# A shared expert's low weight halves split by column chunk inside the token loop, and the routing steps regrouped

## The chip, the cores and the metric

One core of one Trainium2 chip runs the whole kernel. The time is the device time of one execution in microseconds; before the change it is 683.79 us, the median of three executions (683.35, 683.79 and 685.95).

## What is computed

A transformer block with adaptive layer norm over 2 x 1024 tokens of width 512. Cut to what matters:

```python
mod = (silu(c) @ wmod)                        # scales, shifts and gates sa, ca, ga, sb, cb, gb
h = layernorm(x) * (1 + ca) + sa
x = x + ga * attn(h)                          # norm, K V Q, rotary, A = sum of cosines, Y = (A*Q) @ W_out + X
h = layernorm(x) * (1 + cb) + sb
scores = softmax(h @ gate_w)                  # 8 experts, the best 2 of each token
g = silu(h @ w_gate[e]) * (h @ w_up[e])       # 8 experts of hidden size 352
routed = sum over the 2 chosen e of score * (g @ w_down[e])
shared = (silu(h @ sw_gate) * (h @ sw_up)) @ sw_down    # one shared expert, hidden size 704
x = x + gb * (routed + shared)
```

Everything is float32 at the outside. Inside, TensorE multiplies rounded operands, so each operand is kept as a high half (rounded) and a low half (what rounding left), and a product is three matmuls: high by high, high by low, low by high.

## The kernel before, in words

The program is written per engine, and each engine runs its list strictly in that order; engines meet only at semaphores. There are 16 tiles of 128 tokens (`NT`), in 4 groups of 4 (`NG`, `GT`). D = 512 is 4 chunks of 128 (`DC`). The shared expert's 704 hidden units are 6 chunks (`NS`), five of 128 and one of 64, whose gate and up columns lie side by side.

**The shared expert's weights** arrive in `sgraw` [128, 4, 1408] (k chunk, then 704 gate and 704 up columns). ScalarE writes the high halves to `sgu[:, 0]` (`shared_in_hi`), one k chunk of 1408 columns at a time, and VectorE the low halves to `sgu[:, 1]` (`shared_in_lo`, L1083), also one k chunk at a time: four instructions, placed among the attention's last weight steps. TensorE waits for all four before its first gate and up product.

**The attention's last weights.** For two batches, VectorE and ScalarE scale the query weights by the attention's result (`swq`, L1208 and L783), TensorE multiplies them by W_out (`m_matmul`), VectorE scales the first batch's result out of PSUM (`m_block`, L1266) and splits it (`m_block_lo`, L1271). The second batch's product on TensorE waits for banks that `m_block` empties. Then VectorE forms bias rows (`y_bias`), `bc_g`, and, after ScalarE has rounded it, `bh` (L1297). When `bc_g` is there, SyncE reads `bc_s` back from memory (L430).

**The token loop** (`for t in range(NT)` on every engine). TensorE: `y_matmul(t)` (12 products and one for the bias), the logits of a group now and then, `transposes2(t - 2)`, and at t = 6, 9, 12 and 14 one chunk of the shared expert's gate and up for group 0 (`Y_CHUNKS`, `shared_gate_up`), then chunks 4 and 5 behind the loop. VectorE at t: `second_rows(t)` (L1314, then statistics), `residual_part(t + 1)` (L1304), `tokens2_lo(t - 2)` (L1333), at t = 6 eight instructions on the second batch's weights (L1276, L1281), `ffn_rows(t)` (L1326, L1328), and in some t the product and low half of a chunk (L1341, L1349). GpSimd takes one power per tile, ScalarE two evacuations and one scaling per tile.

**Behind the loop** the shared expert runs over the four groups: `shared_gate_up(g)`, `shared_down(g)` on TensorE. VectorE has `s_mul_of` (L1341) and `s_lo_of` (L1349) for each chunk; in `shared(1)` the routing is laid between them: behind the chunk m = 2 `slot_counts` and `expert_order`, behind m = 3 `slot_entries` and `row_ranks`, behind m = 4 `row_entries`, and behind the last chunk `slots` and `entry_experts`. All of them are chains of small instructions, each waiting for the one before it (`link`). `shared_down(1)` on TensorE needs the low half of every chunk of group 1 (`pe.wait_ge(s_lo, NS * g + m + 1)`), and for its fourth tile the row that `shared_rows` has written for its first tile (`s_row`). Then come one-hot rows (L1399 to L1403, used at L2004), the table of slots, and the routed experts in pairs to the end.

Of the kernel before, what the change touches and what calls it, by code (L numbers as in the profile page):

```python
# [23 lines left out]
P = 128  # L24
B, S, D = 2, 1024, 512
T = B * S
NT = T // P
# [4 lines left out]
DC = D // P  # L32
# [30 lines left out]
Y_CHUNKS = {6: 0, 9: 1, 12: 2, 14: 3}  # L63

# [7 lines left out]
def build(nc, X, W_in, b_in, W_out, b_out, gamma, beta, gate_w, w_gate, w_up, w_down,  # L72
# [10 lines left out]
    with ctx:  # L83
# [987 lines left out]
        def _(dve):  # L1071
# [8 lines left out]
            def shared_in_lo(k):  # L1080

                dve.wait_ge(sg_hi, k + 1)
                dve.tensor_tensor(sgu[:, 1, k, :], sgraw[:, k, :], sgu[:, 0, k, :].bitcast(F32), ALU.subtract)\  # L1083
                    .then_inc(sg_lo, 1)
# [174 lines left out]
            for k in range(DC):  # L1259
                scaled_q_lo(1, k)  # L1260
                if k in (1, 2):
                    shared_in_lo(k - 1)
# [95 lines left out]
            shared_in_lo(2)  # L1358
# [10 lines left out]
            shared_in_lo(3)  # L1369
# [4 lines left out]
            for t in range(NT):  # L1374
# [14 lines left out]
                if t in Y_CHUNKS:  # L1389
                    s_mul_of(0, Y_CHUNKS[t])  # L1390

# [14 lines left out]
            def shared(g):  # L1406
                for m in range((DC, 2, 0, 0)[g], NS):
# [7 lines left out]
                    if g == 1 and m < NS - 1:  # L1415
                        if m == 2:
                            slot_counts()
                            expert_order()
                        elif m == 3:
                            slot_entries()  # L1420
                            row_ranks()
                        else:
                            row_entries()
# [9 lines left out]
                if g == 1:  # L1433
                    slots()
                    entry_experts()
# [61 lines left out]
            def expert_order():  # L1497

                count = upto[:, 1, NT - 1, :]
# [11 lines left out]

            def slot_entries():

                count, more, first = upto[:, 1, NT - 1, :], extra[:, 0, :], extra[:, 3, :]
                key, lower, place = order[:, 0, :], order[:, 2, :], order[:, 3, :]
# [10 lines left out]
                assert was == 1  # L1526
                until = extra[:, was, :]
                link(dve.tensor_tensor(first, until, more, ALU.subtract))
                link(dve.tensor_tensor(first, first, place, ALU.subtract))

            def entry_experts():

                key, place, until = order[:, 0, :], order[:, 3, :], extra[:, 1, :]
# [3 lines left out]
                link(dve.tensor_scalar_add(extra[:, 2, :], until, -float(E)))  # L1537
                link(dve.tensor_tensor(held[:, :, :], iota8[:, 0:E, :], extra[:, 2, :].unsqueeze(2).to_broadcast([P, E, E]),
# [15 lines left out]
            def gathered(of, to):  # L1554
# [677 lines left out]
```

## Time and profile before

| | |
|---|---|
| median of three executions | 683.79 us |
| the profiled execution's own time | 685.95 us |
| its span, first to last instruction | 684.2 us |
| TensorE matmul / weight load busy | 649.6 us (95%) / 532.7 us (78%) |
| VectorE busy | 493.1 us (72%), 1084 instructions |
| ScalarE / GpSimd busy | 269.3 us (39%) / 166.9 us (24%) |
| granted TensorE clock, mean | 0.989 of full |

Busy is the time in which an instruction of the engine was under way. Matmuls are pipelined: one is shown as 0.39 us while the next begins 0.23 us after it, so a share of 95% says that TensorE hardly ever stands still, not that it is at its peak. In the timeline a row is start, duration, engine, line, operation, what it writes and reads, and in brackets the idle time before it and what ended that.

### The profile page before, as it was taken

To read this page: it belongs to the slowest core of one execution; us is meant where nothing else is said; L and a number is where in the kernel's file an instruction comes from. 1 tells how busy PE (TensorE), PEld (TensorE's weight loads), DVE (VectorE), ACT (ScalarE), POOL (GpSimd) and SP (SyncE) were. 2 spreads that over 40 slices of the span, in tenths; PEclk is the share of its full clock that TensorE was granted. 3 is DMA by queue.
4 is the path that set the end of the run, shared out by engine and by line. 5 is a ranking of instruction groups with operands and counts; after the bars stand their busy time and mean duration, and the time that the engine had idled before them with its cause. 6 is when DMAs were issued, how large, how long until landed. Compare 5 with 4: busy or idle time off the path is not lost.

```text
span 684.2 us, 10560 instructions
## 1 busy us (share of the span) xinstructions
PE 649.6 (95%) x3666; PEld 532.7 (78%) x3666; DVE 493.1 (72%) x1084; ACT 269.3 (39%) x525; POOL 166.9 (24%) x211
## 2 busy tenths in 40 slices
PE   7799999999898999999989999998999999999995
PEld 3477677777666787788778788787989899898894
DVE  4887789833899997557886783567678696786953
ACT  3455354533353432422101301444447364464531
POOL 1232233310012111100000003221555445453133
PEclk9999999999999999999999999999999999999998
DMA  9913130105045452413032044244767666676144
GB/s 332 385 38 108 28 98 32 35 12 170 22 144 173 138 194 78 153 47 109 0 124 84 1 149 136 89 152 160 122 165 184 115 195 120 164 185 114 44 63 61
DMA packets 41151, 80.80 MB, mean 118 GB/s; under 512 B 5019, under 2 KB 13229, under 8 KB 40566
## 3 DMA queue, kind: packets, MB, share of 16 engines
q1 hardware_dynamic: 33382, 62.06, 27.5%
q0 software_dynamic: 7728, 18.22, 14.5%
q8 instruction: 23, 0.38, 0.2%
q14 instruction: 18, 0.15, 0.1%
HBM read 58.88 MB, written 22.56 MB: 119 GB/s over the span
## 4 chain that ended last, share of the span: by engine, by line
PE 37%; DVE 19%; issue 8%; ACT 5%; DMA 3%; POOL 1%; another core or an unknown queue 0%; POOLq 0%; SPq 0%; ACTq 0%; DVEq 0%
PE bank L1772 10%; PE bank L1774 10%; PE bank L1773 10%; PE bank L2068 2%; DVE gtR L1681 1%; DVE gsel L1649 1%; DVE ht L1637 1%; DMA sdraw<-in_L_ffn_sw_down 1%; DVE rows L1314 1%; ACT ht L962 1%; DVE st L1098 1%; DVE hx L1326 1%; ACT gsel L979 1%; DMA bc_s<-mod_d 1%; DMA out_rows<-xrow 1%
## 5 line engine op out<-in xcount | busy, mean ns | idle before, releaser
L666 POOL DMA_INDIRECT out_rows<-y,si x35 | 54.8, 1565 | 80.6 <-DVE y L1701 72.8
L1772 PE MATMUL bank<-ht,ew 128*128 128x256 f32 (+1 forms) x256 | 74.2, 290 | 0.0
L1773 PE MATMUL bank<-ht,ew 128*128 128x256 f32 (+1 forms) x256 | 73.1, 285 | 0.0
L1774 PE MATMUL bank<-ht,ew 128*128 128x256 f32 (+1 forms) x256 | 73.0, 285 | 0.0
L1772 PE MATMUL bank<-xt,sgu 128*128 128x512 f32 x176 | 69.5, 395 | 2.5 <-DVE xt L1333 2.0
L1774 PE MATMUL bank<-xt,sgu 128*128 128x512 f32 x176 | 68.6, 390 | 0.0
L1773 PE MATMUL bank<-xt,sgu 128*128 128x512 f32 x176 | 68.6, 390 | 0.0
L1772 PE MATMUL bank<-wkv,xt 128*128 128x512 f32 x128 | 54.5, 426 | 2.2 <-DVE xt L1127 2.2
L1773 PE MATMUL bank<-wkv,xt 128*128 128x512 f32 x128 | 51.0, 398 | 0.0
L1774 PE MATMUL bank<-wkv,xt 128*128 128x512 f32 x128 | 50.9, 398 | 0.0
L646 POOL COPY gi<-gidx 128x5 int32 (+1 forms) x8 | 7.7, 960 | 169.4 <-DVEq L1610 129.6
L1773 PEld LDWEIGHTS bank<-ht,ew 128*128 128x128 f32 x256 | 48.3, 188 | 0.0
L1772 PEld LDWEIGHTS bank<-ht,ew 128*128 128x128 f32 x256 | 48.2, 188 | 0.0
L1774 PEld LDWEIGHTS bank<-ht,ew 128*128 128x128 f32 x256 | 48.2, 188 | 0.0
L654 POOL DMA_INDIRECT picked<-h_d,gi x36 | 39.8, 1104 | 22.9 <-issue 8.5
L1772 PE MATMUL bank<-ew,gtR 128*128 128x512 f32 (+1 forms) x96 | 39.0, 406 | 4.3 <-DVE y L1701 4.3
L1772 PEld LDWEIGHTS bank<-xt,sgu 128*128 128x128 f32 x176 | 33.0, 188 | 9.8 <-DVE xt L1333 2.2
L597 POOL TENSOR_TENSOR rs<-ve,nhalf 128x1 f32<-128x1 f32 x16 | 15.4, 961 | 103.7 <-DVE ve L1100 103.7
L1774 PEld LDWEIGHTS bank<-xt,sgu 128*128 128x128 f32 x176 | 33.0, 188 | 7.0
L1774 PE MATMUL bank<-ew,gtR 128*128 128x512 f32 (+1 forms) x96 | 38.2, 397 | 0.0
L1773 PE MATMUL bank<-ew,gtR 128*128 128x512 f32 (+1 forms) x96 | 38.1, 397 | 0.0
L1773 PEld LDWEIGHTS bank<-xt,sgu 128*128 128x128 f32 x176 | 33.1, 188 | 6.3
(372 smaller groups left out, 1636.0 us busy)
## 6 DMA issues: line engine op xcount, KB each, us to landing
xring<-in_L_attn_X SPq DMA_DIRECT2D x32, 256.0 KB, 2.8
ewst<-in_L_ffn_w_gate SPq DMA_DIRECT2D x8, 704.0 KB
ewst<-in_L_ffn_w_up SPq DMA_DIRECT2D x8, 704.0 KB
slots<-in_L_wmod SPq DMA_DIRECT2D x4, 1024.0 KB, 6.5
x_d<-rows SPq DMA_DIRECT2D x16, 256.0 KB, 2.0
h_d<-hx SPq DMA_DIRECT2D x16, 256.0 KB, 2.0
xrow<-x_d SPq DMA_DIRECT2D x16, 256.0 KB, 2.7
out_rows<-xrow SPq DMA_DIRECT2D x16, 256.0 KB, 2.1
```

Source lines behind the costliest of these rows:

```text
L597: pool.tensor_tensor(rs[:, 2, t:t + 1], ve[:, 2, t:t + 1], nhalf[:, 0:1], ALU.pow).then_inc(rs3_ready, 1)
L646: pool.tensor_copy(gi[:, par, :], gidx[:, bass.ds(w * CT, CT)]).then_inc(gi_ready, 1)
L654: pool.indirect_dma_start(out=picked[par][:, j, :], out_offset=None, in_=h2_d, in_offset=bass.IndirectOffsetOnAxis(ap=gi[:, par, j:j + 1], ...
L666: pool.indirect_dma_start(out=out, out_offset=bass.IndirectOffsetOnAxis(ap=si[0:CR[j], par, j:j + 1], axis=0), in_=y[0:CR[j], j, :], in_of ...
L962: nc.scalar.activation(ht[par][:, 0, s, 0:GN], src[:, :], ACT.Copy)\
L979: nc.scalar.activation(gsel[:, j, :], bc_gb[:, 1, :], ACT.Copy, scale=wc[:, par, 1, j:j + 1])\
L1098: link(dve.bn_stats(st6[:, :], row))
L1314: dve.scalar_tensor_tensor(rows[:, j, :], u[:, t % 2, :], mv1[:, t, 0:1], bank[Y_BANKS[t % 2]][:, :], ALU.add, ALU.add).then_inc(x2_ready, 1)
L1772: nc.tensor.matmul(dst, a[0], b[0], start=first, stop=False)
L1773: nc.tensor.matmul(dst, a[0], b[1], start=False, stop=False)
L1774: return nc.tensor.matmul(dst, a[1], b[0], start=False, stop=last)
L2068: nc.tensor.matmul(bank[to[c % 2]][0:n, 0:width], packed[:, k, i * P:i * P + n], tok[part][:, k, :], start=k == 0 and not part, stop=k == ...
```

## The change

On VectorE, `shared_in_lo` is no longer per k chunk (four instructions of 1408 columns ahead of the token loop) but per hidden chunk m (all four k at once: two instructions of 4 x 128 elements, for the last chunk one), and is called inside the token loop at t = 5, 8, 10, 13, 14 and 15, as the last thing of that t. TensorE waits, chunk by chunk, for `sg_lo >= m + 1`. In the routing, `expert_order` and `entry_experts` become part of `slot_entries`; `row_ranks` and `row_entries` become `slot_ranks`, which makes its four gathers for each of the two choices on their own, 128 elements at a time instead of 256. The steps stand behind m = 2 (`slot_counts`), m = 3 (`slot_entries`) and m = 4 (`slot_ranks`). ScalarE, GpSimd and SyncE keep their lists.

```diff
--- before.py
+++ after.py
@@ -61,6 +61,7 @@
 
 
 Y_CHUNKS = {6: 0, 9: 1, 12: 2, 14: 3}
+SHARED_LO = {5: 0, 8: 1, 10: 2, 13: 3, 14: 4, 15: 5}
 
 
 MISC = ["sin_a", "cos_a", "s1", "c1", "sin_b", "cos_b", "q0", "q1", "q2", "q3", "mod", "qrow", "qbias", "a0", "a1"]
@@ -1077,11 +1078,16 @@
                 ins.then_inc(dve_step, 1)
                 dve.wait_ge(dve_step, steps[0])
 
-            def shared_in_lo(k):
-
-                dve.wait_ge(sg_hi, k + 1)
-                dve.tensor_tensor(sgu[:, 1, k, :], sgraw[:, k, :], sgu[:, 0, k, :].bitcast(F32), ALU.subtract)\
-                    .then_inc(sg_lo, 1)
+            def shared_in_lo(m):
+
+                dve.wait_ge(sg_hi, DC)
+                parts = [slice(at + m * P, at + (m + 1) * P) for at in (0, UP_COL)]
+                if m == NS - 1:
+                    parts = [slice(m * P, UP_COL)]
+                for at in parts:
+                    last = dve.tensor_tensor(sgu[:, 1, :, at], sgraw[:, :, at], sgu[:, 0, :, at].bitcast(F32),
+                                             ALU.subtract)
+                last.then_inc(sg_lo, 1)
 
             def shared_down_lo(half):
 
@@ -1258,8 +1264,6 @@
             read_misc("a1")
             for k in range(DC):
                 scaled_q_lo(1, k)
-                if k in (1, 2):
-                    shared_in_lo(k - 1)
 
             def m_block(b, i):
                 dve.wait_ge(mk_mm, DC * (b + 1))
@@ -1355,7 +1359,6 @@
                 m_block(0, i)
             for i in range(DC):
                 m_block_lo(0, i)
-            shared_in_lo(2)
             dve.wait_ge(bout_in, 16)
             y_bias()
             for b in range(B):
@@ -1366,7 +1369,6 @@
             dve.wait_ge(h32_ready, 1)
             dve.wait_ge(st_ready, 1)
             y_bias_rows()
-            shared_in_lo(3)
             dve.wait_ge(mk_mm, B * DC)
             residual_part(0)
             dve.wait_ge(cb_in, 16)
@@ -1388,6 +1390,8 @@
                         m_block_lo_late(i)
                 if t in Y_CHUNKS:
                     s_mul_of(0, Y_CHUNKS[t])
+                if t in SHARED_LO:
+                    shared_in_lo(SHARED_LO[t])
 
             def one_hots(first, n):
 
@@ -1413,14 +1417,7 @@
                         tokens2_lo(NT - 1)
                         shared_down_lo(0)
                     if g == 1 and m < NS - 1:
-                        if m == 2:
-                            slot_counts()
-                            expert_order()
-                        elif m == 3:
-                            slot_entries()
-                            row_ranks()
-                        else:
-                            row_entries()
+                        (slot_counts, slot_entries, slot_ranks)[m - 2]()
                     if g == 2:
                         one_hots(HOTS * (m + 2), HOTS)
                     if g == 3 and m == 0:
@@ -1432,7 +1429,6 @@
                     shared_down_lo(1)
                 if g == 1:
                     slots()
-                    entry_experts()
 
             def shared_rows(g, tiles=range(GT)):
 
@@ -1494,9 +1490,9 @@
 
                 assert at == 1
 
-            def expert_order():
-
-                count = upto[:, 1, NT - 1, :]
+            def slot_entries():
+
+                count, more, first = upto[:, 1, NT - 1, :], extra[:, 0, :], extra[:, 3, :]
                 key, rank, lower, place = [order[:, i, :] for i in range(4)]
                 link(dve.scalar_tensor_tensor(key, count, float(E), iota8[:, 0, :], ALU.mult, ALU.subtract))
                 link(dve.tensor_tensor(held[:, :, :], key.unsqueeze(1).to_broadcast([P, E, E]),
@@ -1508,11 +1504,6 @@
                 for r in range(2 * WIDE, E):
                     link(dve.tensor_single_scalar(key, rank, float(r), ALU.is_ge))
                     link(dve.tensor_tensor(place, place, key, ALU.subtract))
-
-            def slot_entries():
-
-                count, more, first = upto[:, 1, NT - 1, :], extra[:, 0, :], extra[:, 3, :]
-                key, lower, place = order[:, 0, :], order[:, 2, :], order[:, 3, :]
                 link(dve.scalar_tensor_tensor(key, lower, float(CAP - GN), count, ALU.mult, ALU.add))
                 link(dve.tensor_single_scalar(more, key, float(CAP), ALU.is_gt))
                 for r in range(1, ROUNDS):
@@ -1523,19 +1514,14 @@
                     dve.tensor_copy(extra[:, to, 0:step], extra[:, was, 0:step])
                     link(dve.tensor_tensor(extra[:, to, step:E], extra[:, was, step:E], extra[:, was, 0:E - step], ALU.add))
                     was, step = to, 2 * step
-                assert was == 1
                 until = extra[:, was, :]
-                link(dve.tensor_tensor(first, until, more, ALU.subtract))
-                link(dve.tensor_tensor(first, first, place, ALU.subtract))
-
-            def entry_experts():
-
-                key, place, until = order[:, 0, :], order[:, 3, :], extra[:, 1, :]
                 link(dve.tensor_single_scalar(cntf[:, 1:2], until[:, E - 1:E], 0.0, ALU.is_gt))
                 for r in range(2, ENTRIES - E, 2):
                     link(dve.scalar_tensor_tensor(cntf[:, 1:2], until[:, E - 1:E], float(r), cntf[:, 1:2], ALU.is_gt, ALU.add))
-                link(dve.tensor_scalar_add(extra[:, 2, :], until, -float(E)))
-                link(dve.tensor_tensor(held[:, :, :], iota8[:, 0:E, :], extra[:, 2, :].unsqueeze(2).to_broadcast([P, E, E]),
+                link(dve.tensor_tensor(first, until, more, ALU.subtract))
+                link(dve.tensor_tensor(first, first, place, ALU.subtract))
+                link(dve.tensor_scalar_add(extra[:, 3 - was, :], until, -float(E)))
+                link(dve.tensor_tensor(held[:, :, :], iota8[:, 0:E, :], extra[:, 3 - was, :].unsqueeze(2).to_broadcast([P, E, E]),
                                        ALU.is_ge))
                 link(dve.tensor_reduce(extra[:, 0, :], held[:, :, :].rearrange("p e w -> p w e"), AX.X, ALU.add))
                 dve.tensor_scalar_min(ent[:, E:ENTRIES], extra[:, 0, 0:ENTRIES - E], float(E - 1))
@@ -1551,23 +1537,20 @@
 
                 return a[:, :, :, :].rearrange("p k t o -> p (k t o)")
 
-            def gathered(of, to):
-
-                link(dve.tensor_tensor(upto[:, 1:3, :, :], oh[:, :, :, :], of, ALU.mult))
-                link(dve.tensor_reduce(to[:, :, :, 0], upto[:, 1:3, :, :], AX.X, ALU.add))
-
-            pair_e = [P, 2, NT, E]
-
-            def row_ranks():
-
+            def slot_ranks():
+
+                first, place = extra[:, 3, :], order[:, 3, :]
                 link(dve.tensor_tensor(upto[:, 0, :, :], upto[:, 1, :, :], upto[:, 0, :, :], ALU.subtract))
                 link(dve.tensor_tensor(within[:, :, :], within[:, :, :], upto[:, 0, :, :], ALU.add))
-                gathered(within[:, :, :].unsqueeze(1).to_broadcast(pair_e), rr)
-
-            def row_entries():
-
-                for of, to in ((extra[:, 3, :], ahead), (order[:, 3, :], sl), (order[:, 2, :], low)):
-                    gathered(of.unsqueeze(1).unsqueeze(1).to_broadcast(pair_e), to)
+                for k in range(2):
+                    link(dve.tensor_tensor(upto[:, 1 + k, :, :], oh[:, k, :, :], within[:, :, :], ALU.mult))
+                    link(dve.tensor_reduce(rr[:, k, :, 0], upto[:, 1 + k, :, :], AX.X, ALU.add))
+
+                for k in range(2):
+                    for of, to in ((first, ahead), (place, sl), (order[:, 2, :], low)):
+                        link(dve.tensor_tensor(upto[:, 1 + k, :, :], oh[:, k, :, :], of.unsqueeze(1).to_broadcast(full_e),
+                                               ALU.mult))
+                        link(dve.tensor_reduce(to[:, k, :, 0], upto[:, 1 + k, :, :], AX.X, ALU.add))
 
             def slots():
 
@@ -1972,8 +1955,9 @@
                     if m == 0:
                         pe.wait_ge(t2_lo, GT * (g + 1))
                         if g == 0:
-                            pe.wait_ge(sg_lo, DC)
                             pe.wait_ge(m_out, DC)
+                    if g == 0:
+                        pe.wait_ge(sg_lo, m + 1)
                     if n in range(1, DC + 1) or n == DC + 1:
                         pe.wait_ge(s_mul, n - (n == DC + 1))
                     elif n:
```

## Rows read from the trace of the kernel before

**Rows 1.** The waits of TensorE, whole span: waiter, releaser, us in total, times, longest.
```profile
PE bank L1772 <- DVE y L1701: 4.3, 7, 2.0
```
**Rows 2.** TensorE by windows, around 174: length, busy, granted clock, DMA share, GB/s.
```profile
170.20:173.60 3.40, 0.01 (x1) 1.00 0.00 0
174.20:177.60 3.40, 3.40 (x10) 0.51 0.00 0
```
**Rows 3.** Timeline of VectorE, ahead of the token loop.
```profile
171.96 0.74 DVE L1208 SCALAR_TENSOR_TENSOR swq<-wqT,a_col,swq 128x512 fp32r<-128x512 f32 x1
...
177.84 1.62 DVE L1083 TENSOR_TENSOR sgu<-sgraw,sgu 128x1408 fp32r<-128x1408 f32 x1
...
187.96 1.62 DVE L1083 TENSOR_TENSOR sgu<-sgraw,sgu 128x1408 fp32r<-128x1408 f32 x1 [1.45 <-ACT sgu L697]
...
190.40 0.75 DVE L1314 SCALAR_TENSOR_TENSOR rows<-u,mv,bank 128x512 f32<-128x512 f32 x1 [0.15 <-DMA bc_s<-mod_d]
```
**Rows 4.** Timeline of ScalarE, the same stretch.
```profile
170.29 0.70 ACT L783 ACTIVATE swq<-wqT,a_col 128x512 fp32r<-128x512 f32 x1
...
187.83 2.22 ACT L854 ACTIVATE xring<-xring,nm,rs 128x512 f32<-128x512 f32 x3
```
**Rows 5.** The chain that ended last, ahead of the loop: start, us, what.
```profile
184.99 5.33 DMA bc_s<-mod_d
```
**Rows 6.** Timeline of VectorE in the token loop.
```profile
217.29 0.74 DVE L1314 SCALAR_TENSOR_TENSOR rows<-u,mv,bank 128x512 f32<-128x512 f32 x1
...
225.40 1.28 DVE L1281 TENSOR_TENSOR mw<-srow,mw 128x512 fp32r<-128x512 f32 x2
...
236.80 0.74 DVE L1314 SCALAR_TENSOR_TENSOR rows<-u,mv,bank 128x512 f32<-128x512 f32 x1
...
248.51 0.74 DVE L1314 SCALAR_TENSOR_TENSOR rows<-u,mv,bank 128x512 f32<-128x512 f32 x1
...
264.74 0.74 DVE L1314 SCALAR_TENSOR_TENSOR rows<-u,mv,bank 128x512 f32<-128x512 f32 x1
...
273.18 0.75 DVE L1314 SCALAR_TENSOR_TENSOR rows<-u,mv,bank 128x512 f32<-128x512 f32 x1 [1.73 <-PE bank L2123]
```
**Rows 7.** Timeline of TensorE in the token loop.
```profile
215.98 0.50 PE L1772 MATMUL bank<-xt,sgu 128*128 128x512 f32 x1 [2.01 <-DVE xt L1333]
...
226.83 0.47 PE L1772 MATMUL bank<-mw,xt 128*128 128x512 f32 x1 [1.54 <-DVE mw L1281]
...
233.74 0.47 PE L1772 MATMUL bank<-xt,sgu 128*128 128x512 f32 x1
...
250.85 0.47 PE L1772 MATMUL bank<-xt,sgu 128*128 128x512 f32 x1
...
264.40 0.48 PE L1772 MATMUL bank<-xt,sgu 128*128 128x512 f32 x1
```
**Rows 8.** VectorE by windows, routing steps: length, busy (count), clock, DMA share, GB/s.
```profile
305.68:307.30 1.62, 1.45 (x5) 1.00 0.43 162
321.12:323.26 2.14, 1.80 (x10) 1.00 0.00 0
324.80:326.80 2.00, 1.69 (x13) 1.00 0.02 4
335.08:339.55 4.47, 3.79 (x21) 1.00 0.00 0
339.55:342.31 2.76, 2.38 (x15) 1.00 0.00 0
```
**Rows 9.** Timeline of VectorE, the low half that TensorE waits for.
```profile
333.59 0.68 DVE L1349 TENSOR_TENSOR gtS<-bc_s,gtS 128x512 fp32r<-128x512 f32 x1
```
**Rows 10.** Timeline of TensorE behind group 1's gate and up.
```profile
334.32 0.50 PE L1772 MATMUL bank<-sd,gtS 128*128 128x512 f32 x1 [0.55 <-DVE gtS L1349]
...
343.78 0.50 PE L1772 MATMUL bank<-sd,gtS 128*128 128x512 f32 x1 [0.77 <-DVE xrow L1445]
...
354.77 0.38 PE L2004 MATMUL bank<-hot_col,hot_row 128*128 128x240 f32 x1 [0.44 <-DVE hot_col L1403]
```

## The prediction

> **What bounds the kernel now.** I read the waits of TensorE first, to see whether anything but matmuls sets the time. The largest entry of the whole span is 4.3 us in seven pieces [rows 1], in the routed experts: TensorE is the bound, and what holds it up is paid nearly in full. So I looked for the places where it waits for VectorE, since the change touches VectorE's list and one of TensorE's waits, and nothing else. There are three. Ahead of the token loop it stands still for 3.40 us and then runs 3.40 us at a granted clock of 0.51, the lower level [rows 2]. In the loop VectorE goes from tile to tile (its rows at 217.29, 225.40 and 236.80 carry no idle time [rows 6]), and TensorE waits for it 2.01 us before chunk 0 of the shared expert and 1.54 us before tile 8 [rows 7]; its three later rows, to 264.40, carry no wait: from tile 8 on TensorE is the bound. Behind the loop it waits 0.55 us for a low half and 0.77 us for a row [rows 10].
>
> **Ahead of the loop: two low halves that were on the path go.** The second k chunk's low half stood before the last scaling of `swq` on VectorE, which began at 171.96 [rows 3]; its input was there when ScalarE ended at 170.29 + 0.70 = 170.99 [rows 4]. So this and all behind it comes 0.9 us earlier. The third stood at 177.84, between `m_block_lo` and the bias rows, for 1.6 us [rows 3]. Together 2.5 us until `bc_g` is done. The fourth, at 187.96, is taken out too, but what starts the loop then is the read of `bc_s`, issued at 184.99 and 5.33 us under way [rows 5]; second_rows(0) began 0.15 us after a wait for it, at 190.40 [rows 3]. That read is issued when `bc_g` is done, so it lands at 190.32 - 2.5 = 187.8. The other inputs are earlier: ScalarE's first x row comes 2.5 us before 187.83 + 0.8 [rows 4]. The loop on VectorE starts 2.5 us earlier. Bounds: 0.9, if only the first step comes through, and 3.1, if the read lands sooner and TensorE's first product is what is left.
>
> **In the loop: the same work comes back where it hurts.** A pair of 128 x 512 instructions on SBUF takes 1.28 us, and the next one starts about 0.6 us behind each [rows 6], so a chunk costs VectorE 1.2 us, its last result being there 1.28 us after its start. I walk through the six.
>
> Chunk 0 (t = 5): it begins where second_rows(6) began, 217.29 [rows 6], less 2.5, and ends at 216.1. TensorE started this chunk at 215.98 [rows 7] after a wait that ended with `xt`; without the new wait it would now start at 213.5. So its wait grows from 2.01 to some 4.6 us, and the start stays. VectorE then is 2.5 - 1.2 = 1.3 us ahead of before, and so is tile 8, which waits for VectorE (226.83 [rows 7]). A wait of 4.6 us should drop the clock as the one of 3.4 us did [rows 2]: ten matmuls in 3.4 us at half speed, worth about 1.6 us. Most is hidden in TensorE's wait before tile 8, and some 0.5 us reaches VectorE through second_rows(7), which needs tile 7's product.
>
> Chunk 1 (t = 8): this is the step that decides. VectorE finishes tile 8 at 236.80 [rows 6]; less 2.5, plus two chunks (1.2 + 1.28), plus the 0.5 above, the low half is there at 237.3. TensorE, two tiles ahead of VectorE, began the chunk at 233.74 [rows 7] and would be ready even earlier. It waits until 237.3: 3.6 us later than before, and since from here TensorE is the bound, all of it stays. Bounds: 3.1 without the 0.5 (and 2.5 with the largest gain ahead of the loop), 5.2 if only 0.9 was gained there. It stands still for 3.4 to 4.3 us, so the low clock is likely here as well, between 0 and 1.6 us; I take 1.0, nearer to the dropped case, as the wait of 3.40 us dropped it and those of 2.01 and 1.54 did not.
>
> Chunk 2 (t = 10): behind tile 10, at 248.51 + 1.28 = 249.8 [rows 6] against TensorE's 250.85 [rows 7], both shifted alike. Nothing; the cover left is 1.1 us.
>
> Chunk 3 (t = 13): 264.74 + 1.28 = 266.0 [rows 6] against 264.40 [rows 7]: 1.6 us of new wait (1.3 to 1.9 by the gap between instructions). Too short for the clock.
>
> Chunk 4 (t = 14) fits into the 1.73 us in which VectorE waited for TensorE before 273.18 [rows 6]. Chunk 5 (t = 15, 0.68 us) runs while TensorE does chunk 4. Nothing.
>
> Loop: 3.6 + 1.0 + 1.6 = 6.2 us later.
>
> **The routing: more work, ahead of what TensorE needs.** In windows [rows 8]: `expert_order` 2.14 us, `slot_entries` 2.00, `slots` 4.47, `entry_experts` 2.76. Behind m = 3 the block becomes 2.14 + 2.00 + 2.76 = 6.9 us; it starts at 324.80 (it hangs on m = 3's product, not on the block before), ends at 331.7, and chunk 3's low half and chunk 4's product follow, 1.2 us. Behind m = 4 `slot_ranks` has two instructions and 16 of 128 elements. Five of that size took 1.62 us [rows 8], 0.325 each, so 18 x 0.325 = 5.85 us, to 338.75. Then the product of chunk 5 (0.6) and the low half of chunk 4 (0.68), ready at 340.05. Before, it began at 333.59 [rows 9] and TensorE took it at 334.32 [rows 10]. TensorE now takes it at 340.1: 5.8 us later, after standing still for 6.3 us.
>
> Of this something comes back. TensorE waited 0.77 us at 343.78 for the row of group 1's first tile [rows 10]. After: chunk 5's low half ends at 340.9, `slots` 4.5 us behind it at 345.4, the row 1.4 us later at 346.8; TensorE is there only at 343.0 + 5.8 = 348.8. So the 0.8 us goes. The same for the one-hot columns: 0.44 us at 354.77 [rows 10] and 0.52 us at the next, which hung on a transfer in step with VectorE's earlier rows; these are only some 3 us later while TensorE is 5 later. Another 1.0. Net 5.8 - 0.8 - 1.0 = 4.0 us. Bounds: 3.5, with instructions of 0.30 us; 5.8 if nothing comes back. The low clock after 6.3 us is nearly certain by [rows 2]: 1.6 us, at most twice that, at least 0.
>
> The Trainium skill ("TensorE: Matmul & The Clock Gate", Part 1: The HAM clock gate) says that the window in which the gate looks at activity runs freely and is tied to no kernel event. By that rule equal pauses need not have equal results; with no drop at all the sum would lack its clock terms and be 3.1 + 1.6 + 4.0 = 8.7 us, with a drop at every long pause it would be 12.4. The one drop of this trace behind 3.40 us of pause agrees with the latter and cannot show the former.
>
> **Sum.** 3.6 + 1.0 + 1.6 + 4.0 + 1.6 = 11.8 us. Against the profiled execution (685.95, which is a span of 684.2 and 1.75 around it) that is 697.8; that execution was 2.2 above the median of the three, and the forecast goes by the median: 683.8 + 11.8 = 695.6 us. Behind 357 I see nothing that gives it back: TensorE's waits there are those of [rows 1], each on VectorE's rows, which move with it.
>
> **Rivals.**
> Without the clock: the pauses come as said, the clock stays up. 683.8 + 8.7 = 692.5. For it: two of the pauses are near the length of the only one seen. Against: the third is 6.3 us. Chance 0.17.
> The routing hidden: VectorE's chain is longer, but TensorE finds other work or the steps run faster, and only the loop's 6.2 us is paid. 690.0. Against it: TensorE already waited 0.55 us at just this low half [rows 10], so there is no cover. Chance 0.10.
> No gain ahead of the loop: the read of `bc_s` doesn't come earlier or is slower, so the loop starts 0.9 us earlier instead of 2.5 and chunks 0 and 1 come 1.6 us later. 695.6 + 1.6 + up to 1.6 for a second low stretch = 698.0. Chance 0.10.
> The other side: the gain of 2.5 us ahead of the loop is kept to the end, because the low halves run in pauses of VectorE. 683.8 - 2.5 = 681.3. It decides at chunk 1: the low half would have to be there at 233.74 - 2.5 = 231.2, while VectorE ends tile 8 only at 236.80 - 1.3 = 235.5 at the earliest and has no pause before that [rows 6]; and the routing would have to cost nothing. Chance 0.03.
> A wash, gain and loss cancelling between 680.4 and 687.2: it would need chunk 1 without a wait and half of the routing hidden. Chance 0.04.
> The forecast itself: 0.56.
>
> **Numbers.** 0.5% of this kernel is 3.4 us, about what a measurement can tell from no change. Slower by more: 0.93; within: 0.04; faster: 0.03. The range takes in the routing-hidden case at the bottom and the rival without the early gain at the top: 689.5 to 699.5.
>
> **What would show it.** In the profile after: second_rows(0) near 188; TensorE's wait before chunk 0 of 4 to 5 us, before chunk 1 of 3.4 to 4.3 us, before chunk 3 of about 1.6 us, all named after `sgu` L1083 or its new line; a wait of about 6 us on `gtS` in `shared_down(1)`; windows with the clock near 0.5 behind the long ones; the row and one-hot waits gone. Wrong it would be if chunk 1 started without a wait, if VectorE's `slot_ranks` were much shorter than 5.85 us, or if TensorE's later waits shrank by more than 2 us.

## The result, and the profile after

The changed kernel takes 695.24 us (median of 4 runs, 693.85 to 696.95), the kernel before 684.18 us in the same series (683.35 to 685.95). The ratio is 1.016, with a 95% interval of 1.0129 to 1.0191: slower by 11.1 us. Forecast were 695.6 us and a loss of 11.8.

The profiled execution of the changed kernel took 692.15 us, a span of 690.4, and was the fastest of its five, while the one before (685.95) was the slowest of its series. Its page begins so:

```profile
span 690.4 us, 10579 instructions
## 1 busy us (share of the span) xinstructions
PE 650.5 (94%) x3666; PEld 534.1 (77%) x3666; DVE 495.0 (72%) x1099; ACT 269.3 (39%) x525; POOL 166.4 (24%) x211
```

TensorE is still the bound. Its waits, as a list of waiter, releaser, us in total, times and longest:

```profile
PE bank L1755 <- DVE sgu L1088: 9.7, 3, 4.8
PE bank L1755 <- DVE gtS L1353: 6.1, 1, 6.1
...
PE bank L1755 <- DVE y L1684: 2.9, 7, 0.6
...
PE bank L1988 <- DVE hot_col L1407: 1.0, 2, 0.5
PE bank L1755 <- DVE xrow L1441: 0.7, 1, 0.7
```

Before, the longest entry was 4.3 us on `y` [rows 1]. Now two entries of the changed work stand ahead of it: `sgu`, the shared expert's low halves, and `gtS`, the low half behind the routing. The timeline of TensorE shows each of them (start, us, instruction, and in brackets the idle time before it with what ended it):

```profile
212.22 0.77 PE L1755 MATMUL bank<-xt,sgu 128*128 128x512 f32 x1 [4.76 <-DVE sgu L1088]
...
234.72 0.50 PE L1755 MATMUL bank<-xt,sgu 128*128 128x512 f32 x1 [3.52 <-DVE sgu L1088]
...
268.71 0.50 PE L1755 MATMUL bank<-xt,sgu 128*128 128x512 f32 x1 [1.43 <-DVE sgu L1088]
...
344.03 0.80 PE L1755 MATMUL bank<-sd,gtS 128*128 128x512 f32 x1 [6.06 <-DVE gtS L1353]
```

They answer to the rows at 215.98, 233.74 and 264.40 [rows 7] and at 334.32 [rows 10]. The wait for the row of group 1's first tile, 0.77 us before [rows 10], is gone. Behind the three long waits the granted clock falls (window, length, TensorE busy and its count, granted clock, DMA share, GB/s):

```profile
212.30:217.90 5.60, 5.60 (x14) 0.50 0.33 101
234.70:240.00 5.30, 5.28 (x16) 0.68 0.93 301
344.00:350.00 6.00, 5.97 (x18) 0.68 0.00 0
```

The first of them lies at the lower of the two levels, 1.2 GHz, from end to end: 5.6 us, where the one of the kernel before lasted 3.40 [rows 2].

VectorE's timeline has the other side:

```profile
183.90 0.75 DVE L1318 SCALAR_TENSOR_TENSOR rows<-u,mv,bank 128x512 f32<-128x512 f32 x1 [0.81 <-DMA bc_s<-mod_d]
...
223.77 0.75 DVE L1318 SCALAR_TENSOR_TENSOR rows<-u,mv,bank 128x512 f32<-128x512 f32 x1 [1.72 <-PE bank L2107]
...
233.38 1.29 DVE L1088 TENSOR_TENSOR sgu<-sgraw,sgu 128x512 fp32r<-128x512 f32 x2
...
336.88 0.28 DVE L1543 TENSOR_TENSOR upto<-upto 128x128 f32<-128x128 f32 x1
...
342.69 0.69 DVE L1345 TENSOR_TENSOR bc_c<-bc_c,bank 64x512 f32<-64x512 f32 x1
343.30 0.68 DVE L1353 TENSOR_TENSOR gtS<-bc_s,gtS 128x512 fp32r<-128x512 f32 x1
```

The loop starts at 183.90, where it started at 190.40 [rows 3]. Chunk 1's low half begins at 233.38 and TensorE's product of it 1.34 us later. `slot_ranks` runs from 336.88 to 342.69, 5.81 us, and the low half behind it is the one that TensorE waits 6.06 us for.

**Why the two spans differ by 6.2 us and the medians by 11.** 6.50 us of earlier loop start is more than the change gives. 1.2 us of it are there at the last K product already, ahead of all that was changed; from 20 to 25 us the granted clock was 0.66 in the trace of before and 1.00 in that of after. And in the profiled execution of before, the transfer of `sgraw` landed late: ScalarE waited 3.57 us for it ahead of the piece at 169.00. The pause of TensorE in [rows 2] belongs to that too: the same wait, for `m`, is 0.93 us in the kernel of experiment 2. Of after, ScalarE's line:

```profile
165.06 1.38 ACT L698 ACTIVATE sgu<-sgraw 128x1408 fp32r<-128x1408 f32 x1 [0.81 <-DMA sgraw<-in_L_ffn_sw_up]
```

Over several traces the sum can be closed. I cut the span at work that every kernel has: from the last K product on VectorE to second_rows(0); from there to chunk 4 of the shared expert on TensorE; from there to the low half behind the routing; and on to one product with one-hot columns (at 382.71 in the trace of before, 391.61 in that of after). All are in us.

| kernel | to the loop | to chunk 4 | to the low half | to the one-hots |
|---|---|---|---|---|
| before, profiled | 36.83 | 83.67 | 60.25 | 48.39 |
| only the routing part | 34.32 | 83.67 | 66.26 | 48.27 |
| only the loop part | 32.18 | 93.44 | 60.21 | 48.22 |
| the change, three traces | 31.50, 31.60, 32.08 | 94.52, 94.13, 94.63 | 65.61, 66.19, 66.31 | 47.58, 48.71, 47.70 |

Against the undisturbed 34.32 the change, as the mean of its three traces, gains 2.6 us ahead of the loop, loses 10.8 in it, 5.8 at the routing, and gets 0.4 back behind it: 13.6. Behind the last column five of these six traces take 300.2 to 301.5 us, and the profiled execution of after 298.8. In it TensorE's waits on `y` sum to 2.9 us instead of 4.3 [rows 1], and no low clock follows them, as it does in the trace of before:

```profile
476.50 0.50 PE L1772 MATMUL bank<-ew,gtR 128*128 128x512 f32 x1 [1.98 <-DVE y L1701]
```

```profile
478.00:481.00 3.00, 3.00 (x8) 0.50 0.53 63
```

The two later traces of the changed kernel have 4.2 us of waits on `y` again, so this isn't the change's doing.

### The profile page after: what moved, and what is told of

The parts are those of the page before. It is cut to its first block, busy times and chain, and to the rows that moved or that the text cites. A ratio compares the mean times of both kernels' runs of the same rounds, so it can differ in the third digit from the quotient of the medians.

```text
span 690.4 us, 10579 instructions
## 1 busy us (share of the span) xinstructions
PE 650.5 (94%) x3666; PEld 534.1 (77%) x3666; DVE 495.0 (72%) x1099; ACT 269.3 (39%) x525; POOL 166.4 (24%) x211
## 4 chain that ended last, share of the span: by engine, by line
PE 60%; DVE 20%; issue 8%; ACT 5%; DMA 3%; SPq 1%; POOL 1%; POOLq 0%; ACTq 0%; DVEq 0%
PE bank L1755 17%; PE bank L1757 16%; PE bank L1756 16%; PE bank L2052 3%; DVE gtR L1664 1%; DVE gsel L1632 1%; PE bank L1885 1%; DVE st L1104 1%; DVE rows L1318 1%; PE bank L1821 1%; PE bank L1803 1%; DVE ht L1620 1%; DVE hx L1330 1%; ACT ht L963 1%; DMA sgraw<-in_L_ffn_sw_up 1%
## 5 line engine op out<-in xcount | busy, mean ns | idle before, releaser
L1755 PE MATMUL bank<-xt,sgu 128*128 128x512 f32 x176 | 71.4, 406 | 10.1 <-DVE sgu L1088 9.7
L1757 PE MATMUL bank<-xt,sgu 128*128 128x512 f32 x176 | 70.3, 400 | 0.0
L1756 PE MATMUL bank<-xt,sgu 128*128 128x512 f32 x176 | 70.3, 399 | 0.0
L1755 PE MATMUL bank<-wkv,xt 128*128 128x512 f32 x128 | 53.9, 421 | 2.2 <-DVE xt L1133 2.2
L1756 PE MATMUL bank<-wkv,xt 128*128 128x512 f32 x128 | 50.5, 394 | 0.0
L1757 PE MATMUL bank<-wkv,xt 128*128 128x512 f32 x128 | 50.4, 394 | 0.0
L1755 PEld LDWEIGHTS bank<-xt,sgu 128*128 128x128 f32 x176 | 34.1, 194 | 18.2 <-issue 5.8
L1755 PE MATMUL bank<-ew,gtR 128*128 128x512 f32 (+1 forms) x96 | 38.7, 404 | 2.9 <-DVE y L1684 2.9
L1757 PEld LDWEIGHTS bank<-xt,sgu 128*128 128x128 f32 x176 | 34.0, 193 | 7.4
L1756 PEld LDWEIGHTS bank<-xt,sgu 128*128 128x128 f32 x176 | 34.2, 195 | 6.7
L1755 PE MATMUL bank<-sd,gtS 128*128 128x512 f32 x80 | 32.5, 406 | 6.7 <-DVE gtS L1353 6.1
L1757 PE MATMUL bank<-ew,gtR 128*128 128x512 f32 (+1 forms) x96 | 37.9, 395 | 0.0
```

Source lines behind the costliest of these rows:

```text
L1755: nc.tensor.matmul(dst, a[0], b[0], start=first, stop=False)
L1756: nc.tensor.matmul(dst, a[0], b[1], start=False, stop=False)
L1757: return nc.tensor.matmul(dst, a[1], b[0], start=False, stop=last)
```

## The experiments

Each was run beside the kernel before on the same chip; the first four on one chip, with a median of 682.48 us for before, the next four on another, with 682.69, the last two on a third, with 682.70.

**1. The loop part alone.** The routing as before.

```diff
+SHARED_LO = {5: 0, 8: 1, 10: 2, 13: 3, 14: 4, 15: 5}
...
-                if k in (1, 2):
-                    shared_in_lo(k - 1)
...
-            shared_in_lo(2)
...
-            shared_in_lo(3)
...
+                if t in SHARED_LO:
+                    shared_in_lo(SHARED_LO[t])
...
-                            pe.wait_ge(sg_lo, DC)
...
+                    if g == 0:
+                        pe.wait_ge(sg_lo, m + 1)
```

> Only the loop's part of the change: low halves by hidden chunk inside the token loop, routing as before. Theory (two separate costs that add): VectorE is late with chunk 1 by about 3.6 us and with chunk 3 by 1.6 us, with 1 to 2 us more for the low clock behind the long waits; 5 to 8 us slower than before, 689 to 692. Rival (the routing carries the whole cost, and the 2.5 us gained ahead of the loop pay for the waits in it): within 1 us of before.

690.28 us (689.16 to 692.56, 4 runs), ratio 1.0133 (1.0101 to 1.0165): +7.8 us. TensorE's timeline:

```profile
213.63 0.77 PE L1776 MATMUL bank<-xt,sgu 128*128 128x512 f32 x1 [4.75 <-DVE sgu L1088]
...
338.95 0.50 PE L1776 MATMUL bank<-sd,gtS 128*128 128x512 f32 x1 [0.55 <-DVE gtS L1353]
```

The three waits on `sgu` are those of the whole change (9.7 us together), and the one at the routing is back at 0.55 us as in [rows 10]. The loop part costs more than the 6.2 us of the prediction.

**2. The routing part alone.** The low halves where they were before.

```diff
-                        if m == 2:
-                            slot_counts()
-                            expert_order()
-                        elif m == 3:
-                            slot_entries()
-                            row_ranks()
-                        else:
-                            row_entries()
+                        (slot_counts, slot_entries, slot_ranks)[m - 2]()
...
```

> Only the routing's part: the regrouped steps, low halves as before. Theory: TensorE waits about 6 us for the low half of chunk 4 of group 1, gets back about 1.8 us at the row and at the one-hot columns, and pays 1 to 2 us for the low clock; 4 to 6 us slower, 688 to 690. Together with the loop's part it makes the 11 us of the whole. Rival (one wait hides the other): here less than 1 us, and the two parts don't add up to the whole.

688.05 us (686.83 to 689.81, 4 runs), ratio 1.0083 (1.0053 to 1.0113): +5.6 us.

```profile
338.31 0.79 PE L1751 MATMUL bank<-sd,gtS 128*128 128x512 f32 x1 [6.07 <-DVE gtS L1349]
```

The wait is the 6.06 us of the change, without anything of the loop. The two parts sum to 7.8 + 5.6 = 13.4 us, as the 13.6 of the table does. The whole change cost 11.1 in its first series and 12.4 in two later ones; the intervals of the parts (2 us to either side) hold that.

**3. The low halves on GpSimd.** If they cost VectorE's time only, another engine should take them for nothing. GpSimd does all four, ahead of its third powers; the rest is as before.

```diff
+            for k in range(DC):
+                pool.wait_ge(sg_hi, k + 1)
+                pool.tensor_tensor(sgu[:, 1, k, :], sgraw[:, k, :], sgu[:, 0, k, :].bitcast(F32), ALU.subtract)\
+                    .then_inc(sg_lo, 1)
             for t in range(NT):
                 third_power(t)
...
```

> The kernel before with its four low halves (by k chunk, 1408 columns) computed by GpSimd instead of VectorE, behind its last token weight; VectorE has none of them, neither ahead of the loop nor in it. Theory: what is gained ahead of the loop (2.5 us) is kept if nobody has to wait for the halves: 681 to 682.5. It needs GpSimd to be done with the fourth before its first power of the loop (about 190 us) or soon after. Rival: GpSimd is much slower at this than VectorE's 1.6 us (over 5 us each): the fourth half, begun near 185, then holds up the first power and the loop begins later than before, slower by 1 to 3 us.

685.91 us (684.27 to 687.79, 9 runs), ratio 1.0054 (1.0033 to 1.0074): slower than before, with all four taken off VectorE, where 681 to 682.5 us had been expected. In its trace the loop starts 37.99 us behind the last K product, against 34.32. The timelines of GpSimd and of VectorE, side by side in time:

```profile
164.31 6.83 POOL L625 TENSOR_TENSOR sgu<-sgraw,sgu 128x1408 fp32r<-128x1408 f32 x2 [8.30 <-ACT sgu L701]
...
176.51 3.48 POOL L625 TENSOR_TENSOR sgu<-sgraw,sgu 128x1408 fp32r<-128x1408 f32 x1 [5.38 <-ACT sgu L701]
...
187.06 3.24 POOL L625 TENSOR_TENSOR sgu<-sgraw,sgu 128x1408 fp32r<-128x1408 f32 x1 [7.06 <-ACT sgu L701]
...
164.87 6.82 DVE L1206 SCALAR_TENSOR_TENSOR swq<-wqT,a_col,swq 128x512 fp32r<-128x512 f32 x2 [1.08 <-ACT swq L787]
...
176.83 0.68 DVE L1284 TENSOR_TENSOR junk<-bank,bout 128x512 f32<-128x512 f32 x1
177.54 0.69 DVE L1285 TENSOR_TENSOR junk<-junk,bank 64x512 f32<-64x512 f32 x1
178.27 2.26 DVE L1288 TENSOR_TENSOR junk<-junk,bc_s 32x512 f32<-32x512 f32 x1
...
181.28 0.68 DVE L1288 TENSOR_TENSOR junk<-junk,bc_s 32x512 f32<-32x512 f32 x1
...
187.78 3.05 DVE L1300 SCALAR_TENSOR_TENSOR u<-bc_c,std,xring 128x512 f32<-128x512 f32 x1 [2.22 <-ACT xring L858]
```

The instruction at 178.27 takes 2.26 us, the same one at 181.28, with GpSimd idle, 0.68; the first ends 0.54 us behind GpSimd's (179.99). The one at 187.78 took 0.75 us in the changed kernel and 3.05 here, and it ends with GpSimd's too (190.83 against 190.30). The largest loss is the first: the two scalings of `swq` at 164.87 take 6.82 us beside GpSimd's first two pieces, where one took 0.75 in the changed kernel. All of these read two tensors of SBUF. The two at 176.83 and 177.54 ran beside the same GpSimd instruction in 0.68 and 0.69 us: one of their inputs is a bank of PSUM. So VectorE's instructions with two SBUF inputs stood still beside GpSimd's, and those with one input in PSUM did not. The Trainium skill ("SBUF — State Buffer", SBUF: two separate sides) has a rule for it: the two engines share a port pair, which one of them holds for its whole instruction. These rows agree. A low half took 1.62 us on VectorE [rows 3] and 3.24 to 3.48 on GpSimd, so the move made the blocked time twice as long. What I had put up against it, that the third powers are held up, was not it: the first began with idle time ahead of it.

**4. Chunks 1 and 3 one tile earlier.** If the loss of the loop part is where the low halves stand, one tile decides it.

Against the loop-only kernel:

```diff
-SHARED_LO = {5: 0, 8: 1, 10: 2, 13: 3, 14: 4, 15: 5}
+SHARED_LO = {5: 0, 7: 1, 10: 2, 12: 3, 14: 4, 15: 5}
```

> As the loop-only kernel, but chunk 1's low half at t = 7 instead of 8 and chunk 3's at t = 12 instead of 13; the same instructions, one tile earlier. Theory (place, not amount): the waits of TensorE before chunks 1 and 3 go, what is left is the wait before chunk 0 and its low clock; within 1.5 us of before, 682.5 to 685.5. Rival (amount: VectorE has 7.2 us more to do in a loop in which it is the bound): as slow as the loop-only kernel, within 1 us of it.

683.60 us (681.49 to 686.61, 12 runs), ratio 1.0021 (1.0004 to 1.0038): +1.1 us, against +7.8 for the same instructions one tile later. Of the waits on `sgu` one is left, and chunk 1 starts without any:

```profile
PE bank L1776 <- DVE sgu L1088: 4.8, 1, 4.8
```

```profile
232.44 0.47 PE L1776 MATMUL bank<-xt,sgu 128*128 128x512 f32 x1
```

VectorE's work in the loop is the same, only its place is not. So the loss comes nearly whole from the two waits before chunks 1 and 3, with the low clock behind the first: in the traces the stretch from the loop's start to chunk 4 is 6.3 us shorter (87.16 us against 93.44), 3.2 of it ahead of chunk 1, 1.4 between chunks 1 and 2, and 1.7 between chunks 2 and 3.

**5. The clock kept up in the long waits.** The change, with products of the identity in the three long waits, so that TensorE isn't idle; beside it the change once more. Both were run again on a third chip.

```diff
+                    if g == 0:
+                        keep_clock(bank[gate], (20, 16)[m] if m < 2 else 0)
+                        pe.wait_ge(sg_lo, m + 1)
...
+                                if g == 1 and j == 0 and m == NS - 2:
+                                    pe.wait_ge(s_row, 3)
+                                    keep_clock(s_down_bank(t + 1), 26)
                                 if j == 0 or m == NS - 1:
                                     pe.wait_ge(s_lo, NS * g + m + 1)
```

> The changed kernel with small products of the identity matrix added on TensorE in its three long waits (20 calls before chunk 0, 16 before chunk 1, 26 before the fifth chunk of shared_down(1)), into a bank that the next real product clears. All waits and their releasers stay. Theory (the long waits also drop the clock): the stretches at half clock behind them go, and with them 3 to 5 us; 690 to 692 where the changed kernel stands at 695. Rival (the slow clock is hidden by the next wait, or the added products cost as much): within 1 us of the changed kernel.

> The changed kernel as it is, on the same chip as the others of this call. Theory: 11 to 13 us above before, the sum of the two parts as measured alone (7.8 and 5.6). Rival (the parts share a cost, for instance the row and one-hot waits that go): 9 to 11 us.

> The kernel with the small products in the three long waits once more, next to the changed kernel, because single executions of either spread by over 6 us. In the traces the added products took 2.2 us out of the stretch from the loop's start to chunk 3 and 1.6 us out of the one behind shared_down(1)'s wait. Theory (the low clock is paid): over both studies its median is 2.5 to 4 us below the changed kernel's. Rival (another wait takes it up later, where a transfer is late): the medians stay within 1 us.

> The changed kernel on the same chip for that comparison. Theory and rival alike: 11 to 13 us above before.

694.61 us with the products (690.95 to 697.56, 6 runs), 695.08 without (692.68 to 701.23, 6 runs); then 695.54 (691.55 to 697.36, 6) against 695.09 (691.88 to 698.66, 6). The windows of the two kernels on the first of the two chips, with the products first, then without:

```profile
212.00:220.00 8.00, 8.00 (x52) 1.00 0.31 100
338.00:350.00 12.00, 11.74 (x78) 1.00 0.00 0
```

```profile
212.00:220.00 8.00, 7.82 (x24) 0.67 0.28 93
338.00:350.00 12.00, 5.94 (x15) 0.59 0.00 0
```

There the clock is 1.00 (2.4 GHz) where it was 0.67 and 0.59. In the second trace with the products it is 1.00 again from 338 to 350 us, but at chunk 0 only 0.79:

```profile
212.00:220.00 8.00, 8.00 (x49) 0.79 0.31 100
```

The time hardly moves. The 12 runs with the products have a mean of 694.75 us, 16 of the changed kernel (all but the profiled one of its first series) 695.51, with standard deviations of 2.2 and 2.4: 0.8 us faster, give or take 1.8, where the sum has 3.1 us of clock. But the products did more than keep the clock, and the comparison is not a clean one. They ran over. VectorE's low half for chunk 0 and TensorE around it, in the first trace with the products:

```profile
211.84 1.28 DVE L1088 TENSOR_TENSOR sgu<-sgraw,sgu 128x512 fp32r<-128x512 f32 x2
...
210.54 4.73 PE L1770 MATMUL bank<-ident 128*128 128x128 f32 x40 [2.00 <-DVE xt L1337]
215.02 0.47 PE L1755 MATMUL bank<-xt,sgu 128*128 128x512 f32 x1
```

The low half was there at 213.12 us and chunk 0 began 1.90 us behind it, in the second trace 3.51 us, where it is 0.15 us in the change. That delay reaches VectorE as the low clock did: second_rows(7) waits 0.79 and 1.72 us for tile 7's product, against 1.72, 1.40 and 0.64 in the three traces of the change. So at chunk 0 the products cost about what they saved.

Farther on the gain is there. From chunk 1 to chunk 4 TensorE takes 42.12 and 42.11 us with the products and 43.70, 43.69 and 44.96 without; from the product that waited for the routing's low half to the first one with one-hot columns 12.83 and 12.86 against 14.62, 15.74 and 14.73. Between chunk 4 and that low half it is lost again: 67.60 and 69.62 us instead of 65.61 to 66.31. In it ScalarE waits for the transfer of `sdraw`, and TensorE for what comes out of it:

```profile
290.62 1.49 ACT L704 ACTIVATE sd<-sdraw 128x1536 fp32r<-128x1536 f32 x1 [5.39 <-DMA sdraw<-in_L_ffn_sw_down]
...
294.67 0.50 PE L1755 MATMUL bank<-xt,sgu 128*128 128x512 f32 x1 [1.75 <-DVE bc_c L1345]
```

The same piece was at 290.34 in the change without the products, behind a wait of 4.06: the way to chunk 4 was 2.2 us shorter with the products, and the transfer landed no earlier. In the second trace TensorE waited 2.20 us there, and the granted clock over the next 6.00 us was 0.72, another 1.7 us lost. Whether the late landing comes with the products or is chance two traces don't settle. So the clock's price at each place is shown; what a kernel would gain that kept the clock and lost nothing by it, no run shows.

**6. The routing part with its gathers in pairs.** Of the 18 small instructions of `slot_ranks`, 16 gather for one choice at a time. Here each handles both choices: 8 of twice the size.

```diff
-                for k in range(2):
-                    link(dve.tensor_tensor(upto[:, 1 + k, :, :], oh[:, k, :, :], within[:, :, :], ALU.mult))
-                    link(dve.tensor_reduce(rr[:, k, :, 0], upto[:, 1 + k, :, :], AX.X, ALU.add))
...
+                gathered(within[:, :, :].unsqueeze(1).to_broadcast(pair_e), rr)
+                for of, to in ((first, ahead), (place, sl), (order[:, 2, :], low)):
+                    gathered(of.unsqueeze(1).unsqueeze(1).to_broadcast(pair_e), to)
```

> The routing-only kernel, with slot_ranks making its gathers for both choices at once (8 instructions of 256 elements, 0.46 us apart) instead of one at a time (16 of 128, 0.325 us apart). Everything else of the regrouping stays. Theory (TensorE waits for the sum of what stands ahead of the low half): the wait of 6.1 us shrinks by 16 x 0.325 - 8 x 0.46 = 1.5 us to 4.6, the kernel is 1 to 1.5 us faster than the routing-only one, still 4 to 5 us slower than before. Rival (the instruction count doesn't matter, the wait is set by ScalarE's turn): no difference.

685.41 us (683.90 to 687.88, 10 runs), ratio 1.0043 (1.0025 to 1.0062): +2.7 us, against +5.6 with single gathers.

```profile
335.16 0.50 PE L1752 MATMUL bank<-sd,gtS 128*128 128x512 f32 x1 [4.53 <-DVE gtS L1349]
```

The wait is 4.53 us, 1.54 shorter than 6.07, and the time follows it, by the medians by even more. So the wait follows the length of the chain of small instructions ahead of that low half: `slot_ranks` takes 4.30 us here and 5.81 in the change. The 4.53 us that are left go with the other steps laid ahead of it (6.77 us behind m = 3 in the change); no run moves these back one by one.

**7. The low halves in VectorE's gaps.** The first k chunk stays in the scaling of `swq`, the next two go behind `y_bias_rows`, where VectorE waits for the first x row and for `bc_s`; the last one goes into the loop in six pieces, each a quarter of the change's in size, and no later than it is needed.

```diff
+SHARED_LO = {4: 0, 7: 1, 10: 2, 12: 3, 14: 4, 15: 5}
...
-                if k in (1, 2):
-                    shared_in_lo(k - 1)
+                if k == 1:
+                    shared_in_lo(0)
...
-            shared_in_lo(2)
...
-            shared_in_lo(3)
+            shared_in_lo(1)
+            shared_in_lo(2)
...
+                if t in SHARED_LO:
+                    shared_in_lo_last(SHARED_LO[t])
...
-                            pe.wait_ge(sg_lo, DC)
+                        pe.wait_ge(sg_lo, DC + m)
```

> A version meant to beat both: the kernel before, routing untouched; low halves of k chunk 0 where it was, of k chunks 1 and 2 behind the bias rows, where VectorE waits some 2.2 and 0.8 us, and of k chunk 3 by hidden chunk in the loop at t = 4, 7, 10, 12, 14 and 15 (0.5 us each). Theory: the loop starts 2.2 to 2.7 us earlier, VectorE has only 1.0 us more before tile 8, and no long wait arises; 1 to 2 us faster than before, 680.5 to 682. Rival (anything added between tiles 0 and 8 costs more than it saves): within 0.5 us of before or slower.

680.58 us (679.28 to 683.37, 12 runs), ratio 0.9974 (0.9957 to 0.9992): 2.1 us faster than before, the only one of these kernels that is. On VectorE:

```profile
181.71 3.15 DVE L1084 TENSOR_TENSOR sgu<-sgraw,sgu 128x1408 fp32r<-128x1408 f32 x2
...
185.66 0.75 DVE L1326 SCALAR_TENSOR_TENSOR rows<-u,mv,bank 128x512 f32<-128x512 f32 x1
```

The loop starts 31.30 us behind the last K product, as early as in the change (31.50), although three low halves stand ahead of it, two of them just before; and the stretch to chunk 4 takes 84.07 us, 0.4 more than before. That is the "other side" of the prediction's rivals, the gain ahead of the loop kept to the end, once the low halves stand where VectorE has time. Place and amount change together here, as the loop holds a quarter of the low halves; experiment 4 moved the place alone.

## Why the total came out right, and which steps missed

**What bounds the kernel.** TensorE does, and three of its waits for VectorE decide: as predicted.

**Ahead of the loop.** Predicted 2.5 us earlier, measured 2.2 to 2.8 against the undisturbed 34.32 us. It hangs on the read of `bc_s`, whose wait of 0.81 us ends it (183.90).

**Chunk 0.** A wait of 4.6 us was predicted, 4.76 came, and the low clock behind it. How long that lasts was the step that missed: ten matmuls in 3.4 us were taken from [rows 2], here 14 ran in 5.6 us. second_rows(7) waited 1.72 us for tile 7's product, not 0.5, and that delay goes on to chunk 1.

**Chunk 1.** The low half was put at 237.3, so 49.4 us behind the loop's start (190.4 less 2.5 = 187.9); measured is 234.72 - 183.90 = 50.8 for TensorE's product of it. Nearly all of the 1.4 us between is the longer wait of second_rows(7). The wait was predicted at 3.4 to 4.3 us and is 3.52; the clock term, 1.0, measures 5.3 x (1 - 0.68) = 1.7.

**Chunks 2 to 5.** Nothing, as predicted, but chunk 3, whose 1.6 us measured 1.43. In sum the loop part was sized at 6.2 us and costs 7.8, by its own run. In that run's trace the difference is spread: 0.4 us less gained ahead of the loop, 0.6 more to chunk 1, 0.4 more of low clock behind it, 0.1 at chunk 3.

**Routing.** The block behind m = 3 takes 335.68 - 328.91 = 6.77 us for a predicted 6.9, `slot_ranks` 5.81 for 5.85, TensorE's wait 6.06 for 6.3, and the row's 0.8 us came back. So did the 1.0 us of the two waits on one-hot columns that the prediction named; the 1.0 us left in the list are two later ones, which were there before. Low clock behind it: 6.0 x (1 - 0.68) = 1.9 for 1.6. The sum was 5.6, and the routing part alone costs 5.6.

**The clock as a whole.** The low clock came where it was forecast, at three places, and its terms (0.5, 1.0 and 1.6, together 3.1 us) were too small. By experiment 5 it cost 1.6 to 2.9 us between chunks 1 and 4 and 1.8 to 2.9 behind the routing, and by the traces of the change 0.6 to 1.7 ahead of chunk 1. It is seen in the whole time as well: of the changed kernel's 17 runs the three with a mean granted clock of 0.974 to 0.978 took 698.3 to 701.2 us, the other 14, at 0.981 to 0.986, took 691.9 to 697.0. That speaks against the rival "without the clock"; the kernels that kept the clock up, 0.8 us (give or take 1.8) faster than the change, can't decide it, as their products ran over.

The premise was wrong too. The prediction calls the drop of [rows 2] the one of its trace, and takes it that a wait of 2.01 us drops no clock. But in the same trace a wait of 1.98 us, at 476.50, is followed by 0.50. Waits of 2.01 us before chunk 0 were followed by 1.00 in the traces of before and of the routing part alone, and by 0.50, for 3.00 and 3.20 us, in those of experiments 6 and 3.

Equal pauses are where the Trainium skill ("TensorE: Matmul & The Clock Gate", Part 1: The HAM clock gate) was weighed: the gate's window runs freely, tied to nothing in the kernel. Three executions of the changed kernel bear out that equal pauses can have unequal results: behind the pause of 4.76, 4.76 and 4.75 us before chunk 0 the granted clock over the next 6.00 us was 0.51, 0.59 and 0.72, a loss of 2.9, 2.5 and 1.7 us. Behind a pause of 2.41 us, in the kernel of experiment 7, it was 0.68 over 5.40 us.

**The total.** That it came within 0.4 us of 695.24 is partly luck. The forecast stood on 683.8 us for the kernel before, and its median in the later series was 682.5 to 682.7; the loss was 11.1 us in the first series, on four runs of each, and 12.4 in the two later ones. On 682.7 the same 11.8 us give 694.5 for a measured 695.1: a base about 1 us high made up for a loss put 0.6 us low. The two parts alone sum to 13.4 us, 1.6 above their terms, all of it in the loop; why the whole costs 1.0 less than the parts, within their intervals, stays open.

**Rivals.** The routing was not hidden (its part alone costs 5.6 us). The gain ahead of the loop did not fail. The other side did not come about in this kernel: it needed chunk 1's low half in time, and the kernel of experiment 4, with one tile's difference, shows how near that was.

## What to carry to other kernels

An engine that takes its work in order has no small moves: the same six low halves cost 7.8 us behind tiles 8 and 13 and 1.1 us behind 7 and 12, so compare, for each, the time at which it ends with the time at which its reader would start. When work is to leave a busy stretch, look first for the engine's own waits just ahead and put it there. A chain of small linked instructions costs largely by their number: half as many of twice the size took 1.5 us off the wait that followed. And work put into a wait has to end before the wait does: the products of experiment 5 kept the clock up in all places but one and ran over by 1.9 and 3.5 us.

## What the runs showed of the hardware

- GpSimd is no free helper of VectorE: VectorE's instructions with two SBUF inputs stood still beside GpSimd's subtraction (2.26 us for 32 x 512), those with one input in PSUM did not (0.69 us).
- The low clock lasts unequally long behind equal pauses (above), and longer than [rows 2] let me think: up to 5.6 us at 0.50. It also follows pauses as short as 1.98 and 2.01 us, in some executions and not in others.
- The landing of a large read varies from execution to execution. ScalarE's wait for `sgraw` was 3.57 us in the trace of before and 0.51 to 1.87 us in the others, its wait for `sdraw` 3.51 to 5.84. In the trace of before this made the loop start 2.5 us later; a pair of profiled executions should not be subtracted without looking for it.
